# A chain of two transformer attentions on eight cores: the two output projections of a pair of units put next to each other

**Trace summary.** The page is one execution under the profiler, slowest core; times in us unless marked ns, Lnnn a source line. Parts: engine busy times, 40 slices in busy tenths (PEclk is TensorE's granted clock), DMA queues, the critical chain, the costliest instruction groups (busy, mean ns, idle before and its releaser), DMA issues.

```text
span 237.7 us, 5411 instructions; the slowest of 8 cores (233.6 to 237.7 us)
## 1 busy us (share of the span) xinstructions
PE 225.7 (95%) x1990; PEld 191.5 (81%) x1990; DVE 138.2 (58%) x299; ACT 145.8 (61%) x485; POOL 133.2 (56%) x148
## 2 busy tenths in 40 slices
PE   5799999999999999999999999999999998899993
PEld 3477898889899988787888999887888895778882
DVE  1827776574656558356536374463672349988813
ACT  2348788794969523678838365482364456897750
POOL 0285599558798854026944806062735999913110
PEclk9999999999999999999999999999999999999999
DMA  5879958701916003000010000000000000000000
GB/s 109 177 166 249 242 153 223 249 5 31 250 33 180 3 0 124 3 1 0 6 40 3 0 3 0 3 1 0 20 0 1 3 0 0 3 0 17 3 19 28
DMA packets 11004, 13.94 MB, mean 59 GB/s; under 512 B 993, under 2 KB 7778, under 8 KB 10978
## 3 DMA queue, kind: packets, MB, share of 16 engines
q1 hardware_dynamic: 10832, 13.53, 21.6%
q10 hardware_dynamic: 146, 0.07, 0.1%
HBM read 13.27 MB, written 0.33 MB: 57 GB/s over the span
## 4 chain that ended last, share of the span: by engine, by line
PE 81%; DVE 6%; POOL 5%; ACT 3%; DMA 2%; issue 1%; SPq 0%; POOLq 0%; DVEq 0%; ACTq 0%
PE pAB L728 23%; PE pS L728 15%; PE pY L728 13%; PE pO L728 10%; PE pT_ L728 7%; PE pO L858 3%; PE pT_ L858 3%; DMA xc<-in_x 2%; PE pT_ L1111 2%; PE pY L1111 1%; POOL q_rest L372 1%; POOL prob L399 1%; POOL q_lo L372 1%; ACT prob L540 1%; DVE nmx L1280 1%
## 5 line engine op out<-in xcount | busy, mean ns | idle before, releaser
L399 POOL TENSOR_TENSOR prob<-prob,rden 128x512 f32<-128x512 f32 x40 | 41.0, 1040 | 50.7 <-DVE rden L1288 50.2
L540 ACT ACTIVATE prob<-pAB,nmx 128x128 f32<-128x128 f32 x80 | 28.2, 378 | 6.5 <-DVE nmx L1280 6.5
L540 ACT ACTIVATE prob<-pS,nmx 128x128 f32<-128x128 f32 x80 | 28.5, 425 | 0.0
L540 ACT ACTIVATION_READ_ACCUMULATOR prob<-pS,nmx 128x1 f32 x80 | 21.3, 266 | 0.0
L1280 DVE TENSOR_REDUCE nmx<-pAB 128x4 f32<-128x512 f32 x20 | 12.9, 686 | 9.6 <-PE pAB L728 9.6
L540 ACT ACTIVATION_READ_ACCUMULATOR prob<-pAB,nmx 128x1 f32 x80 | 17.3, 217 | 0.0
L1275 DVE COPY kT<-pAB 128x512 f32<-128x512 f32 x10 | 6.9, 692 | 15.5 <-PE pAB L728 15.5
L689 ACT ACTIVATE prob<-prob 128x1024 f32<-128x1024 f32 x10 | 10.6, 1061 | 6.7 <-DVE prob L1438 6.7
L531 ACT ACTIVATE pT<-pO 128x512 f32<-128x512 f32 x10 | 6.0, 604 | 13.6 <-PE pO L858 13.6
L1275 DVE COPY kT<-pS 128x512 f32<-128x512 f32 x9 | 6.2, 690 | 12.8 <-PE pS L728 12.6
L531 ACT ACTIVATE vz<-pO 128x512 f32<-128x512 f32 x10 | 6.0, 598 | 11.9 <-PE pO L858 11.9
(11 more groups left out here) (303 smaller groups left out, 690.1 us busy)
## 6 DMA issues: line engine op xcount, KB each, us to landing
staging<-in_k SPq DMA_DIRECT2D x5, 320.0 KB, 4.2
staging<-in_v SPq DMA_DIRECT2D x4, 320.0 KB, 3.6
staging<-in_q SPq DMA_DIRECT2D x3, 320.0 KB, 6.5
strA<-in_wo SPq DMA_DIRECT2D x1, 800.0 KB, 8.9
strB<-in_wo SPq DMA_DIRECT2D x1, 800.0 KB, 7.6
staging<-in_q_rest SPq DMA_DIRECT2D x3, 240.0 KB, 6.4
row<-in_rows SPq DMA_DIRECT2D x1, 640.0 KB, 10.0
staging<-in_w SPq DMA_DIRECT2D x2, 320.0 KB, 3.1
```

The source lines that it names most:

```text
L399: pool.tensor_tensor(v, v, rden[:, u % 2, hh, :].unsqueeze(2).broadcast_to([P, B, N]), ALU.mult).then_inc(norm_done, 1)
L540: last = nc.scalar.activation(prob[:, u % 2, hh, b * N:(b + 1) * N], duo[u % 2][hh][:, b * N:(b + 1) * N], ACT.Exp, bias=nmx[:, u % 2, hh, ...
```

**Timings so far.**

- time, median of 3 runs: 239.94 us (238.97 to 272.06)
- profiled execution, its own time: 239.51 us
- span of its slowest core, core 1: 237.7 us (8 cores: 233.6 to 237.7)
- granted TensorE clock, mean, core 1: 1.000
- PE busy: 225.7 us, 95%
- ACT, DVE, POOL busy: 145.8, 138.2, 133.2 us
- share of PE in the chain that ended last: 81%
- the spread constants' load: 192 KB, issued at 57.7 us, landed 3.7 us later

**Computes.**

```python
def _attention(x, ctx, wq, wk, wv, wo, bo):
    B, N, _ = x.shape
    M = ctx.shape[1]
    q = (x @ wq).reshape(B, N, HEADS, DHEAD).transpose(0, 2, 1, 3)
    k = (ctx @ wk).reshape(B, M, HEADS, DHEAD).transpose(0, 2, 1, 3)
    v = (ctx @ wv).reshape(B, M, HEADS, DHEAD).transpose(0, 2, 1, 3)
    sim = jnp.einsum('bhid,bhjd->bhij', q, k) * SCALE
    attn = jax.nn.softmax(sim, axis=-1)
    out = jnp.einsum('bhij,bhjd->bhid', attn, v)
    out = out.transpose(0, 2, 1, 3).reshape(B, N, INNER)
    return out @ wo + bo
...
# layer 0
n = _layer_norm(x, ln1_g, ln1_b)
x = x + _attention(n, n, a1_wq, a1_wk, a1_wv, a1_wo, a1_bo)
n = _layer_norm(x, ln2_g, ln2_b)
x = x + _attention(n, context, a2_wq, a2_wk, a2_wv, a2_wo, a2_bo)
x = _geglu_ff(_layer_norm(x, ln3_g, ln3_b), ff_w1, ff_b1, ff_w2, ff_b2) + x
# layer 1: heads of width 8, text and image keys, each with its own softmax
out = (out_text + out_ip) @ Wo.T + bo + hidden_states
```

**Modification.**

`project` of both units of a pair now stands after the query, key and value products, ahead of the transposes; nothing of it is left between the weighing and the query product. Odd units but the last go to a second place, `oT_odd`, in two halves and by two copies: the free end of `vz` and the tile `spread`. The wait for `projected` and its semaphore are gone. As `spread` is thus in use until the second attention ends, its constants are loaded after that, with a semaphore of their own that the first spreading matmul waits for.

```diff
--- before.py
+++ after.py
@@ -238,7 +238,9 @@
         duo = [(pA, pB), (pS0, pS1)]
         pX = [pT_, pO]
         pT_of = [[pT[:, hh, :] for hh in range(2)], [vz[:, hh * T:(hh + 1) * T] for hh in range(2)]]
-        oT_of = [oT[:, :]] * (PAIRS - 1) + [prob[:, 0, 0, :]]
+        oT_odd = [vz[:, B * CTX:B * CTX + 2 * N], spread[:, :, :].rearrange("p k n -> p (k n)")[:, 0:2 * N]]
+        oT_halves = [[oT[:, 0:2 * N], oT[:, 2 * N:4 * N]], oT_odd] * (PAIRS // 2)
+        oT_halves[PAIRS - 1] = [prob[:, 0, 0, 0:2 * N], prob[:, 0, 0, 2 * N:4 * N]]
         pY = [pY0, pY1]
         norm_banks = [(pT_, pO)] * 3 + [(pY0, pY1)]
         x_banks = [pT_, pY1]
@@ -255,8 +257,8 @@
         def yout(b):
             return pY[b // 2][:, (b % 2) * C:(b % 2) * C + C]
 
-        qa_full, qa_done, ka_full, ka_done, projected = (
-            sem(n) for n in ("qa_full", "qa_done", "ka_full", "ka_done", "projected"))
+        qa_full, qa_done, ka_full, ka_done = (
+            sem(n) for n in ("qa_full", "qa_done", "ka_full", "ka_done"))
         v_full, v_done, ahead_full, ahead_done = (sem(n) for n in ("v_full", "v_done", "ahead_full", "ahead_done"))
         turned = [sem(f"turned{hh}") for hh in range(2)]
         ident_in, ln1_in, ln1_full, rows_in, const_in, ctx_in, wA_in, wB_in, kv1_in, stored = (
@@ -283,7 +285,7 @@
             sem(n) for n in ("s1_full", "mx1_done", "sub1_done", "e1_done", "t1_full", "t1_done", "av1_full", "r1_done",
                              "r1_full", "o_copied", "o1_done", "vx_zero"))
         r1_copied, last_done = sem("r1_copied"), sem("last_done")
-        y1_full, x3_done, wo3_in = sem("y1_full"), sem("x3_done"), sem("wo3_in")
+        y1_full, x3_done, wo3_in, spread_in = sem("y1_full"), sem("x3_done"), sem("wo3_in"), sem("spread_in")
 
         block = es.enter_context(nc.Block())
 
@@ -336,7 +338,6 @@
                 load(i)
                 if i == CONST_AT:
                     sp_eng.dma_start(mask[:, :], mask_d).then_inc(const_in, 16)
-                    sp_eng.dma_start(spread[:, :, :], spread_d).then_inc(const_in, 16)
                     sp_eng.dma_start(b1c[:, :], b1_cols).then_inc(const_in, 16)
                     sp_eng.dma_start(kv_w1[:, :], l1_kv[1]).then_inc(kv1_in, 16)
                 if CHUNKS[i][0] == "k2" and i + 1 < len(CHUNKS) and CHUNKS[i + 1][0] == "v2":
@@ -350,6 +351,7 @@
             sp_eng.wait_ge(y_full, 2)
             sp_eng.dma_start(wq_main, l1_wq[0:P]).then_inc(wB_in, 16)
             sp_eng.dma_start(rest1[:, :], l1_wq[P:C]).then_inc(wB_in, 16)
+            sp_eng.dma_start(spread[:, :, :], spread_d).then_inc(spread_in, 16)
             for b in range(B):
                 sp_eng.wait_ge(x3_done, b + 1)
                 sp_eng.dma_start(out_d[b], xc[:, b, :]).then_inc(stored, 16)
@@ -476,7 +478,7 @@
             for b in range(K_STACKS, B):
                 key_halves(b)
             residual(2)
-            pool.wait_ge(const_in, 16 * 3)
+            pool.wait_ge(const_in, 16 * 2)
             for w in range(W1):
                 block_keys(w)
                 if w == 1:
@@ -628,7 +630,7 @@
                 k = h * FT + t
                 act.wait_ge(a_full, A_AT["gate", h, t] + 1)
                 if k == 0:
-                    act.wait_ge(const_in, 16 * 3)
+                    act.wait_ge(const_in, 16 * 2)
                 if k >= 2:
                     act.wait_ge(b_done, B_AT["value", (k - 2) // FT, (k - 2) % FT] + 1)
                 nc.scalar.activation(gl[:, k % 2, 0:HT], pA[:, 0:HT], ACT.Gelu, bias=b1c[:, FT + t:FT + t + 1]).then_inc(a_done, 1)
@@ -902,8 +904,10 @@
                         pe.wait_ge(wB_in, 16)
                 pe.wait_ge(o_done, a * PAIRS + p + 1)
                 for b in range(B):
-                    last = mm(yout(b), oT_of[p][:, b * N:(b + 1) * N], wo[a][:, p, :], p == 0 and b % 2 == 0, p == PAIRS - 1)
-                last.then_inc(y_full if p == PAIRS - 1 else projected, 1)
+                    o = oT_halves[p][b // 2][:, b % 2 * N:b % 2 * N + N]
+                    last = mm(yout(b), o, wo[a][:, p, :], p == 0 and b % 2 == 0, p == PAIRS - 1)
+                if p == PAIRS - 1:
+                    last.then_inc(y_full, 1)
 
             def keys_values(b, kc):
 
@@ -1001,7 +1005,6 @@
                     if p >= 2:
                         for i in range(2):
                             weigh(a, p - 2 + i)
-                        project(a, p - 2)
                     if p + 2 < PAIRS:
                         query(a, p + 2)
                         keys(a, p + 2)
@@ -1014,7 +1017,8 @@
                         for i in range(2):
                             late_values(a, c, 2 * j + i)
                     if p >= 2:
-                        project(a, p - 1)
+                        for i in range(2):
+                            project(a, p - 2 + i)
                     p_transposes(a, p)
                     if p + 3 < PAIRS:
                         query(a, p + 3)
@@ -1129,6 +1133,8 @@
 
             def spread_sums(b):
                 pe.wait_ge(r1_done, b + 1)
+                if b == 0:
+                    pe.wait_ge(spread_in, 16)
                 if b >= 1:
                     pe.wait_ge(x3_done, b)
                 else:
@@ -1294,9 +1300,14 @@
 
             def o_copy(a, p):
                 dve.wait_ge(o_full, a * PAIRS + p + 1)
-                if p % 2 == 1 and p < PAIRS - 1:
-                    dve.wait_ge(projected, a * (PAIRS - 1) + p)
-                nc.vector.tensor_copy(oT_of[p], pX[p % 2][:, :]).then_inc(o_done, 1)
+                if p % 2 == 0:
+                    nc.vector.tensor_copy(oT[:, :], pX[0][:, :]).then_inc(o_done, 1)
+                elif p == PAIRS - 1:
+                    nc.vector.tensor_copy(prob[:, 0, 0, :], pX[1][:, :]).then_inc(o_done, 1)
+                else:
+                    for to, t in zip(oT_odd, (slice(0, 2 * N), slice(2 * N, 4 * N))):
+                        last = nc.vector.tensor_copy(to, pX[1][:, t])
+                    last.then_inc(o_done, 1)
 
             def add_residual(f, halves=range(2)):
 
@@ -1460,7 +1471,7 @@
                 dve.wait_ge(y1_full, b + 1)
                 nc.vector.tensor_tensor(xc[:, b, :], y1, xb[:, b, :], ALU.add).then_inc(x3_done, 1)
 
-            dve.wait_ge(const_in, 16 * 3)
+            dve.wait_ge(const_in, 16 * 2)
             for t in range(FT):
                 hidden(0, t)
                 if t == 0:
```

**Effect.** New time over old: 1.0104, so slower.

The changed kernel takes 241.82 us (median of 4 runs, 241.4 to 242.28), the kernel before 239.53 us (median of 4, 238.97 to 272.06). The run of 272.06 us was in a slower state of the chip and is left out of the ratio; the other three average 239.35 us. The ratio is 1.0104, with a 95% interval of 1.0068 to 1.014: about 2.5 us slower.

The account below looks back on a forecast made before the run. PE was taken as the limit, busy for 95% of the span. 2.0 us lost less 0.6 to 0.8 saved gave net 1.2 us longer: from 239.9 to 241.0 us, expected between 239.4 and 242.4.

Parts of the forecast that it names:

- Each of the two lost covers costs about 1.0 us: First attention, keys of units 2 and 8: without the projection PE waits for ACT's last exponentials, about 1.0 us longer each.
- In the other pairs a query product of 1.05 us covers the exponentials, a tenth may go: Remaining pairs: the query product ahead of the keys just about covers ACT's exponentials; a tenth here and there may go.
- The second of two neighbouring projections costs 0.10 us less, up to 0.8 us in eight pairs: PE, four pairs per attention: a projection behind another takes 0.98 us instead of 1.08, saving at most 0.8 us.
- DVE's extra copy and the dropped wait don't count: The second copy adds some tenths of a microsecond where DVE has room; the dropped wait delayed only DVE's copy, not PE.
- The size: Whole kernel: 2.0 us lost, 0.6 to 0.8 saved, net 1.2 us longer, from 239.9 to 241.0 us.

**Why the prediction was right, and where one step was wrong.**

**Main cause.** The change makes the kernel about 2.5 us slower (ratio 1.0104, interval 1.0068 to 1.014), because in two of eight pairs the projection that was moved away had been running while PE would else have waited for ACT. The query and key products overwrite banks of scores and must wait for ACT's exponentials. With only those two projections put back the kernel takes 239.6 us (1.0009 of the kernel before); with only those two moved, 241.16 us (1.0072). With every projection moved but only half of the exponentials made in the two units that PE waits for (part of the output is then not computed), it takes 239.61 us (1.0006), while the same halving in the old order changes nothing (0.9992). PE's new waits for ACT are shown as 0.69 + 0.18 us in the first pair and 0.92 us in the last one of the first attention; from weighing to weighing these pairs take 1.07 and 0.98 us longer.

The two pairs lack cover for different reasons. In the first one ACT is late: in the trace before it makes four copies of weights ahead of the exponentials (31.33 to 33.84 us) and only two in the next pair (45.06 to 46.38 us), and the last exponential of the even unit starts 36.23 - 33.64 = 2.59 us after the second weighing, against 48.79 - 47.37 = 1.42 us in the next pair. In the last one ACT is on time (75.09 - 73.67 = 1.42 us), but no query product stands ahead of the keys. This is read from the trace and was not tried by a run.

**Each of the two lost covers costs about 1.0 us: right.** The forecast took the start of the last exponential that must be done, added the 0.56 us after which a key product had started in the first pair, and compared this with the time at which PE would be free. That this key product was already held by ACT is borne out by the trace before, but only just: its first matmul is 0.31 us ahead of the second (36.79 and 37.10), against 0.23 to 0.24 us where nothing is held, so the hold was about 0.08 us. PE's timeline in the kernel before, this key product and that of the next pair:

```profile
36.79 0.47 PE L728 MATMUL pAB<-n_hi,k_hi 128*128 128x512 f32 x1
37.10 0.40 PE L728 MATMUL pAB<-n_hi,k_lo 128*128 128x512 f32 x1
...
50.47 0.40 PE L728 MATMUL pAB<-n_hi,k_hi 128*128 128x512 f32 x1
50.70 0.39 PE L728 MATMUL pAB<-n_hi,k_lo 128*128 128x512 f32 x1
```

In the trace after, PE's stretches from weighing to weighing are 1.07 and 0.98 us longer there, and the key products start 0.53 and 0.54 us behind their last exponential. In the first pair most of the wait falls on the query product (0.69 us of idle time), which waits for the first head, and the forecast spoke of the key product alone; the sum is the same, as PE runs the two one behind the other.

**In the other pairs a query product of 1.05 us covers the exponentials, a tenth may go: right.** The two middle pairs of the first attention are 0.05 us longer each, the second attention 0.05 us in all. In the second pair the hold shows at the key product: its first matmul is 51.29 - 51.01 = 0.28 us ahead of the next one, against 50.70 - 50.47 = 0.23 before.

**The second of two neighbouring projections costs 0.10 us less, up to 0.8 us in eight pairs: wrong.** This is the step that failed. It was read from one place, where the first of two projections took 1.08 us and the second was followed by an fp32r product 0.98 us after its start. In the changed kernel the pair takes 1.09 + 1.08 us, and with ten projections made twice in a row each two take 2.17 to 2.21 us where a projection or transposes follow. The 0.98 belongs to the border and not to the projection: what is missing there comes back in the fp32r product behind it, whose first two matmuls take 0.58 us where the same two take 0.46 (90.18 to 90.64 us in the trace before). The other border counts as well: a projection between a weighing and an fp32r product takes 1.08 us in the trace before, although fp32r follows:

```profile
48.34 1.35 PE L728 MATMUL pY<-strA,oT 128*128 128x160 f32 x8
49.42 0.50 PE L728 MATMUL pAB<-n_hi,q_hi 128*128 128x512 f32 x1
```

When it is moved away, the weighing still takes its 0.98 us (48.99 to 49.97 in the trace after), and the projection takes 1.08 to 1.09 us in its new place. With six pairs brought together and only the two harmful ones left apart nothing is gained either (239.6 us, 1.0009).

The Trainium skill, in "Perfetto Trace Analysis", section "Tensor Engine Instruction (MATMUL, LD_WEIGHTS)", says that the start shown for a matmul is that of its prefetch, and that its end is computed and not observed. It follows, as our reading, that the distance between two starts is a cost only within a stream of one kind or between equal borders, and the traces agree: 1.09 and 1.08 us between equals, 0.98 at the border to fp32r.

**DVE's extra copy and the dropped wait don't count: right.** The two half copies take 395 and 416 ns against 693 for the whole, 0.12 us more. With the copies, the second place, the dropped wait and the later load of the spread constants alone, all projections in their old places, the kernel takes 239.26 us against 239.4 (0.9996, interval 0.9986 to 1.0007). The Trainium skill's "VectorE: DVE Perf Modes", section "The TRN2 errata", gives a fixed part of 120 cycles at 0.96 GHz to a copy out of PSUM, an estimate by it of 0.125 us for a second copy; the traces agree.

**The size.** The forecast was about 1.2 us longer: 2.0 lost, 0.6 to 0.8 saved. Measured are about 2.5 us by the times and 2.25 us from the first weighing to the end in the profiles, so the change was forecast at about half its size. The missing term is the saving, which does not exist; without it the forecast is 2.0 us and the tenths allowed for the other pairs, which came to 0.2. That the times differ by 0.2 us more than these stretches is within the interval of the ratio (1.6 to 3.4 us). That the forecast time of 241.0 us lies only 0.8 us below the measured 241.82 is in part luck: it was built on 239.9 us, a median of three runs with the one of 272.06 us among them, where the others of that kernel average 239.35 us. From that base the forecast would have been about 240.5 us.

**What to carry to other kernels.**

Work that stands between a producer and a product that must wait for another engine is a cover; before moving it, compare the time at which the wait would end with the time at which the engine would be free, pair by pair, and look at the first and the last round of a loop by themselves: here they were the ones in which the other cover came too short or was missing. Six of eight moves cost 0.2 us together and two cost 1 us each. Do not take a gain from the distance of starts across a border between two kinds of matmul: look for the same border, or for the next instructions giving it back.

**What the runs showed of the hardware that was not expected.**

The time from the first weighing of a pair's odd unit to the end is the same on every core of a profiled execution within 0.1 us (204.0 to 204.1 us in the kernel before), but the start of that weighing is not: in the same execution it was 29.49 us on one core and 33.64 on another. So the cores' spans (233.6 to 237.7 us) differ by what happens in the first 34 us. On core 1 the 0.55 us of difference between before and after arises at one place: the fp32r matmuls of 512 columns follow each other at 0.43 us until 16.06 us before and until 17.25 us after, and two matmuls later at 0.23 us.

```profile
15.64 0.63 PE L728 MATMUL pAB<-n_lo,q_hi 128*128 128x512 f32 x1
16.06 0.47 PE L728 MATMUL pS<-n_lo,k_hi 128*128 128x512 f32 x1
16.37 0.43 PE L728 MATMUL pS<-n_lo,q_hi 128*128 128x512 f32 x1
16.63 0.40 PE L728 MATMUL pAB<-n_rest,k_rest 96*128 96x512 f32 x1
```

```profile
16.82 0.63 PE L730 MATMUL pAB<-n_rest,k_rest 96*128 96x512 f32 x1
17.25 0.57 PE L730 MATMUL pAB<-n_rest,q_rest 96*128 96x512 f32 x1
17.66 0.40 PE L730 MATMUL pS<-n_rest,k_rest 96*128 96x512 f32 x1
```

The first fence is the kernel before, the second the one after. The rate rises by nearly a factor of two in the middle of the same series of products, with PE busy without a break from 14 to 17 us in both. It looks like the step from 1.2 to 2.4 GHz, but that is not shown: the granted clock reads 1.00 in every stretch from 12 to 18 us of both profiles. What sets the moment was not tried. For a reader of such traces it means that a difference of half a microsecond between two spans can come from here, and that stretches measured from a common instruction behind it are steadier than spans. It also helps to see how the single timed run of the kernel with doubled projections could point the wrong way: 0.86 us of its 9.7 us above the kernel before went missing ahead of the first weighing.
